# Row sums of squares on TensorE: one float32 matmul with ones, or two single-pass matmuls of a high and a low fp32r part made by GpSimd

## What was changed

The sum `ysum` is no longer multiplied by TensorE as float32. GpSimd writes its value rounded to fp32r into `ys_hi` and the rest into `ys_lo` (one buffer each, in memory that `S` uses in the other stages), and TensorE multiplies both with ones of type fp32r into the same PSUM column. The ones are set by GpSimd and no longer loaded. GpSimd splits chunk c+1 in its program ahead of the `rstd` of chunk c, once TensorE has multiplied the parts of chunk c.

```diff
--- before.py
+++ after.py
@@ -81,8 +81,9 @@
         hT_hi = sb("hT_hi", [P, KH, TOK], F32R)
         hT_lo = sb("hT_lo", [P, KH, TOK], F32R)
         acc = sb("acc", [P, CH, HID])
-        const = sb("const", [P, 2 * P + 2])
-        ident, triu, ones = const[:, 0:P], const[:, P:2 * P], const[:, 2 * P:2 * P + 2]
+        const = sb("const", [P, 2 * P])
+        ident, triu = const[:, 0:P], const[:, P:2 * P]
+        ones = sb("ones", [P, 2], F32R)
         halfneg = sb("halfneg", [P, CH])
         minus = sb("minus", [P, 1])
         rstd = sb("rstd", [P, CH])
@@ -112,6 +113,10 @@
         L = sb("L", [P, HPT, CH, P], stack=mix)
         xs = sb("xs", [P, CH, P], stack=mix)
         xsd = sb("xsd", [P, BATCH, NST, P], stack=mix)
+        parts = ExitStack()
+        ys_hi = sb("ys_hi", [P, P], F32R, stack=parts)
+        ys_lo = sb("ys_lo", [P, P], F32R, stack=parts)
+        parts.close()
         S = sb("S", [P, BATCH, NST, P], stack=mix)
         dt_tok = sb("dt_tok", [P, CH, HEADS], stack=mix)
         a_tok = sb("a_tok", [P, CH, HEADS], stack=mix)
@@ -236,6 +241,9 @@
         ylo_early = sem("y_lo_chunk_0_but_last_tile")
         ysum_fold = sem("squares_folded")
         ysum_ok = sem("squares_of_tiles_summed")
+        ys_hi_ok = sem("squares_sum_hi_ready")
+        ys_lo_ok = sem("squares_sum_lo_ready")
+        ones_ok = sem("onesounded")
         ms_ok = sem("mean_square_ready")
         acc_ok = sem("accumulated")
 
@@ -567,9 +575,11 @@
                 return mm
 
             def squares(q, r):
-                e.wait_ge(ysum_ok, done(q + 1))
-                e.matmul(pw[:, r * CH // 2, 0:2], ysum[:, r, :], ones,
-                         start=True, stop=True).then_inc(pe_var, 1)
+                e.wait_ge(ones_ok, done(1))
+                e.wait_ge(ys_hi_ok, done(q + 1))
+                e.matmul(pw[:, r * CH // 2, 0:2], ys_hi[:, :], ones[:, :], start=True, stop=False)
+                e.wait_ge(ys_lo_ok, done(q + 1))
+                e.matmul(pw[:, r * CH // 2, 0:2], ys_lo[:, :], ones[:, :], start=False, stop=True).then_inc(pe_var, 1)
 
 
             def lora_13(i, ps):
@@ -1518,7 +1528,7 @@
         @block.gpsimd
         def _(e):
             for s in (c_half, wx_lo_ok, wz_lo_ok, wo_lo_ok, xsd_ok, acol_ok, wexp_ok, y_add, y_ok, e2_free, rstd_ok, ln_r, ln_p, ln_n, m_lo1,
-                      m_lo3, m_lo2, m_z):
+                      m_lo3, m_lo2, m_z, ys_hi_ok, ys_lo_ok, ones_ok):
                 e.sem_inc(s, 1)
             e.memset(halfneg[:, :], -0.5).then_inc(c_half, 1)
             e.memset(hv[:, 3:4], 0.5 * math.log(2.0)).then_inc(c_half, 1)
@@ -1591,8 +1601,19 @@
                 e.wait_ge(ln_n, done(c + 1))
                 e.tensor_tensor(nmr[:, c:c + 1], nmr[:, c:c + 1], rln[:, c:c + 1], ALU.mult).then_inc(ln_r, 1)
 
+            def sum_parts(q, c):
+
+                e.wait_ge(pe_var, done(q))
+                e.wait_ge(ysum_ok, done(q + 1))
+                e.tensor_tensor(ys_hi[:, :], ysum[:, c % 2, :],
+                                ones[:, 0:1].bitcast(F32).to_broadcast([P, P]), ALU.mult).then_inc(ys_hi_ok, 1)
+                e.wait_ge(ys_hi_ok, done(q + 1))
+                e.tensor_tensor(ys_lo[:, :], ysum[:, c % 2, :], ys_hi[:, :].bitcast(F32),
+                                ALU.subtract).then_inc(ys_lo_ok, 1)
+
             low_x(0)
             low_z(0)
+            e.memset(ones[:, :].bitcast(F32), 1.0).then_inc(ones_ok, 1)
             low_x(1)
             low_z(1)
             e.wait_ge(dt_cp, done(4))
@@ -1632,8 +1653,13 @@
                 low_o(n - 1, TPG - 1)
                 for c in range(CH):
                     q = g * CH + c
+                    if c == 0:
+                        e.wait_ge(pe_off, done(n))
+                        sum_parts(q, c)
                     if last and c >= 1:
                         ln_first(c - 1)
+                    if c < CH - 1:
+                        sum_parts(q + 1, c + 1)
                     e.wait_ge(ms_ok, done(q + 1))
                     e.tensor_tensor(rstd[:, c:c + 1], ms[:, c:c + 1], halfneg[:, c:c + 1], ALU.pow).then_inc(rstd_ok, 1)
                     if not last and c == 5:
@@ -1686,7 +1712,7 @@
     x_c, B_c, C_c = np.split(conv, [TILES, TILES + GROUPS])
     convx = np.concatenate([B_c[:, None], x_c.reshape(GROUPS, TPG, P, TAPS + 1)], 1).reshape(PAIRS, P, TAPS + 1)
     eye = np.eye(P, dtype=np.float32)
-    const = np.concatenate([eye, np.triu(np.ones((P, P), np.float32)), np.ones((P, 2), np.float32)], 1)
+    const = np.concatenate([eye, np.triu(np.ones((P, P), np.float32))], 1)
 
     base = np.zeros((LG, 2 * HID), np.float32)
     base[0:R, 0:HID], base[R:LG, 0:HID] = np.asarray(L0_ffn_lora_A1), np.asarray(L0_ffn_lora_A3)
```

## The program it belongs to

```python
y = y * jax.nn.silu(gate)
yg = y.reshape(b, l, G, GROUP_SIZE)            # b*l = 1024 tokens, G = 8, GROUP_SIZE = 1024
var = jnp.mean(yg * yg, axis=-1, keepdims=True)
y = (yg * jax.lax.rsqrt(var + EPS)).reshape(b, l, DIN) * norm_w
return y @ out_proj_w.T
```

## The kernel as it stood

| | before |
|---|---|
| time, median of 3 runs (lowest to highest) | 1785.1 us (1784.83 to 1785.25) |
| profiled execution, its own time; its span | 1786.94 us; 1785.1 us |
| TensorE matmul busy | 1751.3 us, 98% |
| TensorE weight load busy | 1477.1 us, 83% |
| VectorE busy | 1343.6 us, 75% |
| ScalarE busy | 1137.4 us, 64% |
| GpSimd busy | 718.5 us, 40% |
| chain that ended last, TensorE's share | 88% |

### Its profile

The page is one execution under the profiler, slowest core; times in us unless marked ns, Lnnn a source line. Parts: engine busy times, 40 slices in busy tenths (PEclk is TensorE's granted clock), DMA queues, the critical chain, the costliest instruction groups (busy, mean ns, idle before and its releaser), DMA issues.

```text
span 1785.1 us, 33180 instructions
## 1 busy us (share of the span) xinstructions
PE 1751.3 (98%) x10359; PEld 1477.1 (83%) x10359; DVE 1343.6 (75%) x1619; ACT 1137.4 (64%) x2138; POOL 718.5 (40%) x713
## 2 busy tenths in 40 slices
PE   7999999999999999999999999999999999889998
PEld 6888888888888888888888888888888888678877
DVE  7788868886888778886888688868888688854444
ACT  4788648873888378864887388837885488432221
POOL 1465226531564146512662156414661356232310
PEclk9999999999999999999999999999999999999999
DMA  4233113310232023301331123203330223112201
GB/s 160 109 117 105 38 53 106 123 59 35 91 114 100 6 88 106 123 18 58 115 110 59 35 100 107 99 6 98 113 106 23 72 100 107 38 28 84 80 18 42
DMA packets 58056, 140.43 MB, mean 79 GB/s; under 512 B 7120, under 2 KB 18672, under 8 KB 49840
## 3 DMA queue, kind: packets, MB, share of 16 engines
q1 hardware_dynamic: 58032, 140.13, 23.5%
HBM read 137.49 MB, written 2.62 MB: 78 GB/s over the span
## 4 chain that ended last, share of the span: by engine, by line
PE 88%; DVE 6%; issue 3%; ACT 2%; SPq 0%; DMA 0%; POOL 0%; DVEq 0%; ACTq 0%; POOLq 0%
PE pz L440 8%; PE pz L442 8%; PE pz L441 8%; PE px L440 8%; PE px L442 7%; PE px L441 7%; PE pd L522 6%; PE pd L555 6%; PE pd L556 5%; PE pd L557 5%; PE pw L532 5%; PE pw L511 5%; PE pw L502 3%; PE pd L763 1%; PE pd L764 1%
## 5 line engine op out<-in xcount | busy, mean ns | idle before, releaser
L835 ACT ACTIVATE L<-Ab,a_col 128x128 f32<-128x128 f32 x1024 | 306.9, 388 | 10.0 <-POOL a_col L1545 5.8
L1106 DVE SCALAR_TENSOR_TENSOR u<-px,convx,u 128x1022 f32<-128x1022 f32 (+2 forms) x213 | 272.4, 1279 | 26.0 <-DVE u L1106 9.8
L440 PE MATMUL pz<-hT_hi,wz_hi 128*128 128x512 f32 (+1 forms) x664 | 270.9, 408 | 0.0
L440 PE MATMUL px<-hT_hi,wx_hi 128*128 128x512 f32 (+1 forms) x656 | 263.0, 401 | 2.1 <-DVE hT_lo L1305 1.7
L442 PE MATMUL pz<-hT_hi,wz_lo 128*128 128x512 f32 (+1 forms) x664 | 259.7, 391 | 0.0
L441 PE MATMUL pz<-hT_lo,wz_hi 128*128 128x512 f32 (+1 forms) x664 | 259.5, 391 | 0.0
L442 PE MATMUL px<-hT_hi,wx_lo 128*128 128x512 f32 (+1 forms) x656 | 256.9, 392 | 0.0
L441 PE MATMUL px<-hT_lo,wx_hi 128*128 128x512 f32 (+1 forms) x656 | 256.6, 391 | 0.0
L1142 DVE TENSOR_TENSOR L<-L,G 128x1024 f32<-128x1024 f32 x128 | 166.7, 1341 | 90.1 <-ACT L L847 90.1
L301 POOL TENSOR_TENSOR xsd<-xs,w_st 128x384 f32<-128x384 f32 x126 | 102.1, 831 | 252.6 <-DVE xs L1148 252.6
L555 PE MATMUL pd<-wo_hi,y_hi 128*128 128x512 f32 x496 | 199.2, 402 | 3.3 <-DVE y_lo L1221 3.3
(11 more groups left out here) (196 smaller groups left out, 3645.2 us busy)
## 6 DMA issues: line engine op xcount, KB each, us to landing
Ab<-acum_scr SPq DMA_DIRECT2D x64, 1024.0 KB, 4.6
wx_raw<-in_wpair SPq DMA_DIRECT2D x73, 256.0 KB, 3.0
wz_raw<-in_wpair SPq DMA_DIRECT2D x73, 256.0 KB, 3.1
wo_raw<-in_wo SPq DMA_DIRECT2D x64, 256.0 KB, 2.6
wx_raw<-in_w1T SPq DMA_DIRECT2D x10, 256.0 KB, 2.9
wz_raw<-in_w3T SPq DMA_DIRECT2D x10, 256.0 KB, 2.9
wo_raw<-in_w2T SPq DMA_DIRECT2D x10, 256.0 KB, 3.0
y<-in_hT SPq DMA_DIRECT2D x4, 512.0 KB, 6.8
```

Source lines behind the costliest of these rows:

```text
L440: e.matmul(ps[0:rows, b, :], w_hi[:, k, 0:rows], hT_hi[:, k, t], start=(k == 0), stop=False)
L835: a = e.activation(L[:, h, c, :], Ab[:, h, c * P:(c + 1) * P], ACT.Relu, bias=a_col[:, c, h:h + 1], scale=-1.0)
L1106: e.scalar_tensor_tensor(u3[:, :, back:LEN], ps[:, :, 0:LEN - back], w(TAPS - 1 - back), u3[:, :, back:LEN], ALU.mult, ALU.add).then_inc(s ...
```

## Timing with the edit

The kernel needs nearly the same time, 0.25% more.

| | before | after |
|---|---|---|
| median (lowest to highest) of 10 runs each | 1785.3 us (1784.83 to 1786.74) | 1790.28 us (1788.57 to 1791.0) |
| ratio, 95% interval | | 1.0025 (1.0017 to 1.0034) |
| profiled execution, its own time; span | 1786.94 us; 1785.1 us | 1790.25 us; 1788.4 us |

The change makes the kernel slower, by 5.0 us between the medians and by 3.0 to 6.1 us by the interval. The profiled executions are 3.3 us apart: that of before lies 1.6 us above its own median, that of after on its median.

The account below looks back on a forecast made before the run. The prediction took TensorE to bound the kernel (98% busy, 88% of the chain). It added 1.9 us of late resumption in the last group and about 0.3 us for waits to 1785.1, giving 1787.3 us, range 1784.6 to 1790.5.

Parts of the forecast that it names:

- Within 0.2%: Whole kernel: the predicted time stays within 0.2% of the time before; chance 0.68.
- slower by over 0.2%: Whole kernel: the time grows by more than 0.2%; chance 0.24.
- TensorE's own work does not change: TensorE's small matmul at each chunk: two loads and two matmuls before and after, so no gain counted.
- The allowance of about 0.3 us for more waits: TensorE, 64 times: three waits in place of one, 0 to 3 us possible, about 0.3 us put in the sum.
- The way to the other side: All 64 chunk boundaries: single-pass pair 0.1 us cheaper, 6.4 us in all, about 1780.6 us; faster by over 0.2% had 0.08.
- the seven looped groups hide the split: Looped groups: split of about 0.95 us hidden; rstd delays of 0.7 to 0.9 us absorbed by VectorE's lead.
- in the last group the rstd of chunk 0 comes about 0.95 us later: Last group: chunk 2's sum about 0.95 us later, its own split adds 0.95; TensorE resumes about 1.9 us late.
- The later chunks have slack and pass this on.: Last group, chunks after chunk 2: they have slack and pass on TensorE's lateness of about 1.9 us.

## Looking back

### Why the prediction was right on the kind of cost and short on its size

The measured time, 1790.28 us, lies inside the range given (1784.6 to 1790.5), but only by 0.2 us and 3 us above the likeliest value (1787.3); that the range held is in part luck, for its sum lacks most of the delay. "Within 0.2%" was the favourite; the medians moved by 0.28%, and "slower by over 0.2%" had 0.24.

The main cause: in the last group GpSimd splits the sum of chunk c+1 before it makes the rstd of chunk c, whose input is already there. VectorE waits for this rstd 1.62 us on average in chunks 0, 1 and 2, where it had waited 0.73 us, and its program in this group has no slack: fold, normalise, statistics of the layer norm, split of `y` and merge of the next weights follow each other. With the rstd moved ahead of the split in the last group, and all else of the change kept, the kernel took 1786.2 us (ratio to before 1.0006, 0.9997 to 1.0015). With the splits kept in place and their results never read, it took 1790.4 us, as much as with the change (1790.3).

- Said: TensorE's own work does not change, since the float32 matmul already shows as two loads and two matmuls. Right: from it to the next product it took 0.14 us before and 0.13 us after, and two single-pass matmuls without any split gave 1785.7 us (ratio 1.0001). The allowance of about 0.3 us for more waits is too small for the runs to confirm or refute. The way to the other side, a pair 0.1 us cheaper at each of 64 chunks, had no row behind it, and it did not come about: the difference was 0.01 us.
- Said: the seven looped groups hide the split. Right: with the change there alone the kernel took 1785.6 us (ratio 1.0003). In two of their eight chunks VectorE idles longer for the rstd too, 1.35 and 1.56 us in place of about 0.74, but in the second of them it finishes `y_lo` of the next chunk at 411.0, and TensorE takes up that chunk only behind the small matmuls of 411.8.
- Said: in the last group the rstd of chunk 0 comes about 0.95 us later, the split of chunk 2 adds as much, and TensorE resumes 1.9 us late. Nearly right: counted from the group's first small matmul, the sum of chunk 2 is multiplied 8.80 us later in place of 7.24, 1.56 us more, and behind its second matmul the first product starts 1.8 us later (9.48 against 7.69).
- Said: "The later chunks have slack and pass this on." This is the step that failed. The sum took the lateness as settled once TensorE had resumed. TensorE did catch up a little in these chunks, VectorE did not. The late rstds added up: VectorE's accumulation was 0.92, 1.81 and 2.52 us behind at chunks 0, 1 and 2, and 2.55 us at chunk 3 (21.89 against 19.34 us from the same origin). So was the merge of the next weights (`wo_raw`), in which VectorE reads the PSUM that TensorE then fills with its first transposes: a wait of 0.50 us became 1.94 us. The lateness of TensorE grew from 1.1 us at the sum of chunk 3 to 2.55 us behind this wait. A sum that stops at the first stall counts one late rstd of the three that add up.
- Not in the sum at all: at the group's end GpSimd is still busy with the norm of chunk 6 when `ms` of chunk 7 arrives, since that norm had been held up as well; the rstd starts 0.78 us after `ms` does, in place of 0.23. TensorE multiplies the sum of chunk 7 2.6 us late (43.51 against 40.89), and the first product of the feed-forward part starts 3.15 us late (52.24 against 49.09).

Of the difference of the medians, 5.0 us, the traces locate 3.4 us between the last group's first small matmul and the end. Ahead of this point the two traces agree within 0.1 us. The other 1.6 us were not found as a term, but the times show where they can come from. Those of either kernel leave a gap in their middle (none between 1785.7 and 1786.4 before, none between 1789.2 and 1790.1 after), and the median lies below it before and above it after; below the gaps the means of the two kernels are 3.7 us apart, above them 3.9 us. What makes the gap, and whether the change makes the longer times more frequent (seven of ten in place of three), stays open.

The clock takes part in both directions. Behind the wait of 3.65 us for chunk 2, the granted clock of TensorE is at the lower of its two levels (1.2 GHz; 0.50 from 1549 to 1553) in the kernel before already. Products of 512 columns start 0.43 us apart there and 0.23 us apart at the higher level (2.4 GHz). In the kernel before this lasts from 1547.9 to 1553.9, in the kernel after from 1549.6 to 1554.0: it resumed later but ended at nearly the same time, so that part of the longer wait was given back, and 1.56 us at chunk 2 were 1.12 us at chunk 3. Where the second stall was longer, the clock fell a second time. The timeline with the change in the last group alone, behind the wait for `wo_raw`:

```profile
1564.97 0.30 PE L611 MATMUL px<-const,acc 128*128 128x128 f32 x1 [2.39 <-DVE wo_raw L1350]
...
1566.40 0.63 PE L563 MATMUL pd<-wo_hi,y_hi 128*128 128x512 f32 x1
1566.83 0.63 PE L564 MATMUL pd<-wo_lo,y_hi 128*128 128x512 f32 x1
```

The windows of that kernel and of the kernel after over the same stretch (from : to, length, busy time of PE, PEld, DVE, ACT and POOL, granted clock, DMA share, GB/s):

```profile
1565.00:1570.00 5.00, 5.00 (x17) 4.01 (x18) 3.56 (x7) 2.60 (x3) 2.21 (x3) 0.66 0.00 0
```

```profile
1565.00:1570.00 5.00, 4.17 (x21) 3.51 (x22) 3.84 (x8) 3.47 (x5) 2.01 (x3) 1.00 0.01 2
```

With 0.66 in place of 1.00 the sum of chunk 5 came at 33.3 us in place of 31.7, though both had left the wait at 25.7. Most of this did not reach the end: the first product of the feed-forward part started 1.1 us later than in the kernel after (53.31 against 52.24), and the span ended at 248.4 against 248.3. So in these traces the second fall of the clock cost TensorE 1.6 us where it happened and about 0.1 us in the end.

### What to carry to other kernels

A small operation on an engine that is idle half of the time is free only if nothing behind it in that engine's program is awaited by an engine without slack. In the seven looped groups the late rstd cost nothing; in the last one it cost nearly the whole slowdown. Put the scalar that another engine is idling for first, and the split for the next chunk after it. When a change delays a producer once for each chunk, follow the delay through every in-order engine to its last consumer and ask at each whether that engine idles at all; the slack of the bottleneck engine says nothing of the engine that feeds it. Replacing a float32 matmul by two single-pass ones won nothing here, where the matmul has two columns (0.14 and 0.13 us to the next product).

### What the runs showed of the hardware beyond that

The first operation of the split took 0.40 us as a rule, but 1.25 to 1.32 us in 8 of 64 cases, once in each of the eight groups. In the looped groups it is always the same chunk. By the timeline of the kernel after, there and in the last group (DVE's operation starts shortly ahead, and GpSimd's ends with it or some 0.25 us later):

```profile
401.60 1.22 DVE L1135 SCALAR_TENSOR_TENSOR CT<-CT,u 128x1024 f32<-128x1024 f32 x1
401.76 1.31 POOL L1608 TENSOR_TENSOR ys_hi<-ysum,ones 128x128 fp32r<-128x128 f32 x1 [4.16 <-DVE ysum L1242]
...
403.15 0.46 POOL L1611 TENSOR_TENSOR ys_lo<-ysum,ys_hi 128x128 fp32r<-128x128 f32 x1
```

```profile
1567.69 1.22 DVE L1231 TENSOR_TENSOR y_lo<-y,y_hi 128x1024 fp32r<-128x1024 f32 x1
...
1567.91 1.25 POOL L1608 TENSOR_TENSOR ys_hi<-ysum,ones 128x128 fp32r<-128x128 f32 x1 [2.93 <-DVE ysum L1242]
```

Even an operation on one element for each partition is held up this way: `nmr`, 0.19 us as a rule, took 1.26 us at 1559.22, beside a `y_lo` of VectorE from 1559.21 to 1560.43. The page "SBUF — State Buffer" of the Trainium skill, section "Who interferes with whom", says that a VectorE instruction with two SBUF inputs contends with a GpSimd instruction that reads SBUF, that the port pair they share is an exclusive lock, and that issue order decides who blocks. All three operations of VectorE are of this kind and started first (beside `nmr` by 0.01 us), and the trace agrees: some 0.9 to 1.1 us more. Beside a VectorE operation of the same length with one input in PSUM (`px`) the split was not held up:

```profile
412.36 1.28 DVE L1116 SCALAR_TENSOR_TENSOR u<-px,convx,u 128x1022 f32<-128x1022 f32 x1
412.48 0.40 POOL L1608 TENSOR_TENSOR ys_hi<-ysum,ones 128x128 fp32r<-128x128 f32 x1 [3.45 <-DVE ysum L1242]
```

No run here took the overlap away by itself.

GpSimd's two-input operation grows by 2.17 ns for each element (1.28 us for 512 elements, 2.39 us for 1024). The page "GPSIMD Engine Reference" of the Trainium skill, section "Elementwise — side-by-side cycle accounting", gives about 2.6 cycles of 1.2 GHz for an element, which is the same slope. At 128 elements this slope gives 0.28 us of the 0.46 us that the second operation of the split took; the rest, 0.18 us, is about the same as at 512 and 1024 elements (0.17 us).
